# GpSimd's pause in the scatter and the gather of expert rows: behind every fourth indirect DMA in place of every second

### What is the reference?

```python
x = x + attn_a(layernorm(x))        # x: 8 x 256 x 256, causal, 16 heads
x = x + ffn(layernorm(x))
x = x + attn_b(layernorm(x))        # not causal
x = x + ffn(layernorm(x))           # the same weights as the first ffn

def ffn(x):                          # 2048 rows, 64 experts, the 4 best of each row
    logits = flat @ router_w
    scores = softmax(logits)
    _, topk_idx = top_k(logits + router_bias, 4)
    topk_scores = take_along_axis(scores, topk_idx); topk_scores /= topk_scores.sum(-1)
    routed = sum over the 4 of topk_scores * expert(row)     # silu(x wg) * (x wu), times wd
    shared = (silu(x swg) * (x swu)) @ swd
    return routed + shared
```

### What was edited?

The same fill and wait are issued half as often: once behind the four DMAs of a row tile in the scatter, once behind four of the gather. The indirect DMAs, their order, buffers and waits stay.

```diff
                     for k in range(K):
                         pool.indirect_dma_start(xd[:, :], bass.IndirectOffsetOnAxis(ap=slot[:, i, k:k + 1], axis=0),
                                                 xn_all[:, i, :], None).then_inc(scattered.sem, 16)
-                        if k % 2:
+                        if k == K - 1:
                             pause()
...
                         pool.indirect_dma_start(gring[n % GRING], None, yd[:, :],
                                                 bass.IndirectOffsetOnAxis(ap=slot[:, b * TB + m % TB, m // TB:m // TB + 1], axis=0)
                                                 ).then_inc(g_in[n % GRING].sem, 16)
-                        if m % 2:
+                        if m % 4 == 3:
                             pause()
```

### What does the profiler show before the change?

How to read it: one execution, slowest core, us unless ns; L and a number is a source line. 1 busy time by engine, 2 the same in 40 slices (tenths; PEclk the granted TensorE clock), 3 DMA queues, 4 the chain that set the end, 5 groups by cost and what they waited for, 6 DMA issues and landing times. The chain is left out here.

```text
span 1092.5 us, 23407 instructions
## 1 busy us (share of the span) xinstructions
PE 899.7 (82%) x7194; PEld 644.6 (59%) x7194; DVE 705.6 (65%) x2286; ACT 474.8 (43%) x994; POOL 503.4 (46%) x689
## 2 busy tenths in 40 slices
PE   6995999998795989996877799998582698997772
PEld 5773666664453867875665355555352577885651
DVE  6888898867951556454665899938891265644453
ACT  3653566551101545652554588863310354562000
POOL 3001254436776333317783333322777532323776
PEclk9997999998898999998988799999697798999886
DMA  8387999909997899853488887403924699873443
GB/s 272 59 157 130 186 256 238 277 15 271 280 241 219 258 308 278 254 166 103 121 189 195 123 116 117 60 1 88 303 96 135 203 282 286 270 237 102 128 117 107
DMA packets 159162, 197.84 MB, mean 181 GB/s; under 512 B 17376, under 2 KB 137696, under 8 KB 155872
## 3 DMA queue, kind: packets, MB, share of 16 engines
q1 hardware_dynamic: 118688, 111.40, 44.9%
q0 software_dynamic: 22848, 68.18, 20.0%
q10 hardware_dynamic: 17504, 16.78, 4.7%
HBM read 132.86 MB, written 90.18 MB: 204 GB/s over the span
## 5 line engine op out<-in xcount | busy, mean ns | idle before, releaser
L1015 ACT ACTIVATE tmp<-ps 128x256 f32<-128x256 f32 (+1 forms) x344 | 156.1, 477 | 131.1 <-PE ps L956 76.3
L1161 ACT ACTIVATE tmp<-ps 128x384 f32<-128x384 f32 (+1 forms) x256 | 134.9, 544 | 61.0 <-PE ps L730 38.3
L555 POOL DMA_INDIRECT xd<-big,slot x128 | 127.9, 999 | 61.6 <-issue 43.1
L493 POOL COPY arena<-negmax 24x2048 bf16<-24x2048 bf16 x32 | 60.5, 1892 | 133.4 <-ACT negmax L1015 91.4
L639 PE MATMUL ps<-arena 96*128 96x256 bf16 (+1 forms) x512 | 98.1, 278 | 17.1 <-DVE tmp L1394 7.2
L596 POOL DMA_INDIRECT spill<-yd,slot x96 | 95.9, 999 | 31.5 <-issue 12.8
L956 PE MATMUL ps<-ident,big 128*128 128x128 f32 x512 | 74.3, 290 | 34.8 <-issue 33.7
L1758 DVE SCALAR_TENSOR_TENSOR tmp<-tmp,ps 128x128 f32<-128x128 f32 x128 | 36.7, 286 | 102.4 <-ACT tmp L1246 101.6
L727 PE MATMUL ps<-arena 120*128 120x256 bf16 (+1 forms) x512 | 100.8, 264 | 0.5 <-ACT tmp L1161 0.2
L1394 DVE TENSOR_REDUCE tmp<-ps 128x2 f32<-128x512 f32 x128 | 81.7, 683 | 10.4 <-PE ps L639 10.4
L1768 DVE COPY tmp<-ps 128x256 f32<-128x256 f32 x128 | 52.2, 422 | 53.0 <-PE ps L985 30.0
(11 more groups left out here) (203 smaller groups left out, 1866.9 us busy)
## 6 DMA issues: line engine op xcount, KB each, us to landing
big<-xd POOLq DMA_DIRECT2D x128, 256.0 KB, 4.8
arena<-parts SPq DMA_DIRECT2D x192, 128.0 KB, 5.7
xd<-zero SPq DMA_DIRECT2D x8, 2048.0 KB, 13.9
spill<-in_we SPq DMA_DIRECT2D x128, 128.0 KB, 3.5
yd<-tmp POOLq DMA_DIRECT2D x64, 256.0 KB, 3.2
yd<-tmp ACTq DMA_DIRECT2D x64, 256.0 KB, 3.8
arena<-in_we SPq DMA_DIRECT2D x14, 1024.0 KB, 6.8
yd<-zero SPq DMA_DIRECT2D x8, 1024.0 KB, 23.2
```

Of the source, the lines that this page charges most:

```text
L555: pool.indirect_dma_start(xd[:, :], bass.IndirectOffsetOnAxis(ap=slot[:, i, k:k + 1], axis=0), xn_all[:, i, :], None).then_inc(scattered.s ...
L1015: return act.activation(dst, src, ACT.Copy)
L1161: act.activation(prob[h % 8][:, 0:n], ps[2 + h % 2][:, 0:n], ACT.Exp).then_inc(exp_ready.sem, 1)
```

### How fast was the old version?

| what | value |
|---|---|
| time of three runs | 1098.96, 1091.2, 1098.69 us; median 1098.69 us |
| profiled execution | 1094.02 us, its span 1092.5 us, mean granted clock 0.913 |
| busy share of the span | PE 82%, DVE 65%, GpSimd (POOL) 46%, ScalarE (ACT) 43% |
| indirect DMA, scatter (L555) | 128, 127.9 us busy, mean 999 ns |
| indirect DMA, gather (L596) | 96 into `spill`, 95.9 us, mean 999 ns; 32 into `tables`, 31.4 us, mean 981 ns |
| pause fill (L455) | 128, 28.8 us, mean 225 ns |
| chain that ended last, from 767 us on | `xd` L555 4.6%, `spill` L596 2.7%, `tables` L596 0.8%, pause L455 1.0% of the span |
| DMA | 181 GB/s over the span |

### Did it help?

Run time went down by 0.59%.

The change takes 1091.34 us (median of 15 runs, 1088.08 to 1094.39), the kernel before 1098.15 us (15 runs, 1091.2 to 1105.19): a ratio of 0.9941, 95% interval 0.9925 to 0.9957. That is 6.5 us less (0.0059 x 1098.15), by the interval 4.7 to 8.2 us; the two medians alone differ by 6.8 us. The profiled execution took 1090.27 us, its span 1088.7 us.

A forecast was written before the change was run, and what follows sets the result against it. GpSimd's issue of indirect DMAs was taken to set the pace in all four loops; 3.2 + 1.5 + 2.5 + 2 = 9.2 us off 1098.7 or 1094.0 us gave 1089.5 or 1084.8, taken as 1088.0 us, range 1080 to 1096.

The forecast's parts named there:

- The price of a pause: All four loops: a pause costs 0.20 us, its 0.50 us less a 0.30 us gap; 64 removed give 12.8 us.
- The second gather: Second round's gather: 2 us counted of 3.2, as late shared-expert steps of VectorE and TensorE are woven into it.
- strongest way to a slower end: Indirect DMAs without a pause run longer and block GpSimd; at 64 places 52 us lost, about 1150 us; slower by over 1%: 0.07.
- The second scatter: Second round's scatter: all 3.2 us count, since expert loads wait for the last scatter and DMA is half idle.
- The first scatter: First round's scatter: 1.5 us counted of 3.2, as DMA is 0.94 busy and TensorE works beside it.
- The first gather: First round's gather: 2.5 us counted, as VectorE waits for rows and follows GpSimd, and the next attention follows VectorE.
- The sum: Gains counted over the four loops, 9.2 us in all, taken off the kernel before.

### Why was the prediction right, and which terms were off?

**The main cause of the outcome.** The kernel became 6.5 us faster (medians 1098.15 and 1091.34 us, ratio 0.9941) because GpSimd issues the second round's scatter and gather faster, 3.4 and 3.2 us on the means, and what waits for their end comes that much sooner. With the pauses halved in the second round alone the kernel took 1091.14 us against 1098.38 us, ratio 0.9932 (0.9906 to 0.9958); halved in the first round alone it took 1095.71 us, ratio 0.9995 (0.9966 to 1.0024), no gain clear of the noise. The steps of single loops below come from eight traces, one each of the two kernels and of six variants (the pauses halved in one round only; either kernel with the zero fill of `yd` issued earlier; either kernel with a load of the next attention issued later). In every loop four of the traces have the old pauses, one behind every second indirect DMA, and four the new.

**The price of a pause: right.** The prediction read that a pause costs 0.20 us, its 0.50 us less the issue gap of 0.30 us that comes in its place, 12.8 us for the 64 that go. The second gather's issue fell from 86.3 us in all four traces with the old pauses to 82.9 to 83.4 us, that is 3.2 us on the mean or 16 x 0.20. Over the four loops the issue fell by 4.0, 1.9, 3.4 and 3.2 us on the means, 12.5 us in all. The prediction's strongest way to a slower end, longer single DMAs, did not come: the mean in the scatter is 989 ns against 999. Only in the first gather did the 64 DMAs grow, from 65.8 to 66.9 us on the means; why was not tested.

**The second scatter: right.** It was counted in full, 3.2 us. From its first DMA to the first load of expert rows it took 93.8 to 94.7 us with the old pauses and 90.6 to 91.0 us with the new, 3.4 us on the means; the load follows the end of the issue by 2.1 us either way.

**The first scatter: right in kind and size, with one reason too many.** 1.5 us were counted because DMA was 0.94 busy and TensorE at work beside it. The issue fell from 93.1 to 88.3 us, but the first load came 96.0, 96.5 and 95.5 us after the first DMA with the old pauses and 95.0, 94.3 and 93.8 us with the new: 1.6 us on the means. The rest became a longer wait for the scattered rows, 2.4 to 4.2 us with the old pauses and 5.3 to 6.5 us with the new. What holds the rows is the zero fill of `yd` on the same DMA engines, and perhaps in part the weight loads queued behind it, which the same edit moved: with the fill issued earlier the DMA share of 300 to 338 us fell from 0.99 to 0.42, and then the halved pauses were worth 3.3 us (94.1 to 90.8 us, one trace of each). TensorE was as busy in that stretch (34.70 of 38 us against 35.31), so its work was no reason.

**The first gather: this term failed.** The prediction said that VectorE waits 27.6 us for gathered rows, hence follows GpSimd's issue, and counted 2.5 us. The issue did fall, by 1.9 us on the means (91.0 to 88.4 us in the two kernels themselves), but VectorE's last add came 94.4, 95.0 and 93.2 us after the first DMA with the old pauses and 96.1, 94.8 and 95.2 us with the new: no gain. The step that failed is to read a wait for rows as a wait for their issue. At the loop's end, 566 to 584 us, DMA was 0.97 to 1.02 busy, up to 578 us with the next attention's stores and stack load (the load of its queries and keys) beside the gather, and VectorE's last add came 5.3 to 7.7 us behind the end of the issue, in place of 3.4 to 3.5 us. With the first stack load moved behind the gather it came 3.4 us behind it, at 92.5 us with the new pauses against 94.4 us with the old, one trace of each; that this load is the whole of it was not shown, since the stores stayed.

**The second gather: too small.** 2 us were counted, because VectorE's and TensorE's shared-expert steps are woven into it. These steps did not hold it: the issue fell by 3.2 us, with DMA 0.44 busy from 1040 to 1080 us, and the kernel's last instruction ends 6.8 us behind the end of the issue in all eight traces.

**The sum.** Read from the steps on the means: 1.6 - 1.2 + 3.4 + 3.2 = 7.0 us, against 6.5 us measured (4.7 to 8.2) and 9.2 us forecast. The 1.2 us of loss in the first gather are inside that step's own spread. By these steps the forecast was 2.2 us too large: 3.7 us in the first gather, where 2.5 us were counted and 1.2 us lost, less 1.5 us by which the other three came out above their terms. The predicted 1088 us also leaned on the one profiled execution before, 1094.02 us; the 15 runs of before had their median at 1098.15 us. That 1091.34 us lies between 1080 and 1096 us says little of the single terms: off that median the range took in any gain from 2 to 18 us.

The trace bears on two statements of the Trainium skill. "DMA: Bandwidth & Descriptors", section "SWDGE vs HWDGE vs iDMA", says that the DMAs issued from GpSimd and those issued from SyncE feed different queues inside the same 16 engines, which take turns between them. The runs with and without the fill agree that the two share the engines, since with SyncE's fill in place the wait for GpSimd's rows was 4.5 us longer (6.47 and 1.94 us); that the queues take turns is not shown by any run here. Its section "Anatomy of one DMA — SWDGE (gpsimd) path" gives about 2.0 us plus the bytes at 436 GB/s; for the 128 KB of one indirect DMA that is an estimate by that page of 2.3 us. The trace of the change agrees where DMA has room (2.39 us from the start of the second scatter's last DMA, at 848.00 us, to its landing) and not where it is full (6.94 us in the first scatter, from 337.50 us).

### What carries over to other kernels?

A pause that stands in place of an issue gap costs its own time and the restart behind it, less that gap (here 0.22 + 0.28 - 0.30 = 0.20 us); look at the gap that comes in its place before counting. Here a faster issue was worth its full time only where the DMA engines had room in the stretch where the loop ends: read the DMA share there, and the wait behind the last issue, before crediting it. A wait for rows names neither their issue nor their transfer; which of the two it is shows in the time from the end of the issue to the landing.

### What did the runs show of the hardware that was not expected?

- Whether the DMA engines are full is not read off the bytes: in the change 151 GB/s went with a busy share of 1.02, as the profile counts it (572 to 578 us, where VectorE stood still for rows), and 334 GB/s with 0.97 right behind it.
- Between the loops the same code differed from trace to trace by more than a single loop's gain: from the first load of expert rows to the first gather 146.5 to 151.2 us, in the second round 147.2 to 153.2 us, with no order by the pauses. The two profiled executions before and after, 3.8 us apart, could not have shown the 6.5 us by themselves; the steps of single loops, and the medians of many runs, could.
- Behind some pauses of the second scatter before, GpSimd's restart took 0.52 to 0.55 us in place of 0.28 (six between 801 and 824 us; two in the change), the first four while VectorE was working on the expert slots. Four fewer of them are 1.0 us, and the loop's 64 DMAs took 0.5 us more (63.4 to 63.9 us); with the 3.2 us that were counted this makes the 3.7 us by which that loop's issue fell. What makes such a restart long was not tested.
